# Tokenizer weight spread: two of a tile's four weight pairs by DMA through DRAM instead of TensorE

## The diff under test

For tiles 0 to 14 only the pairs 0 and 1 are spread by TensorE. For pairs 2 and 3 SyncE writes the weight rows of four chunks from `a_sb` to DRAM (four writes of 16 rows of 2 KB), waits for the writes, and reads them back in two loads that repeat each of 8 rows of 8 KB on 8 partitions (64 partitions, 512 KB each) into the new tile `a_far`; `va_mul` takes its last two pairs from there. Tile 15 is spread by TensorE as before. The load of tile t+4 stands behind these transfers of tile t in SyncE's list. To make room, `half_px` holds one half tile instead of two, so the halving of one half waits for the quartering of the half before it.

```diff
@@ -98,7 +98,7 @@
     v_sb = sb("v_sb", [P, 2, NCH, CH])
     qk = sb("qk", [P, NCH, CH])
     va = sb("va", [P, NCH, CH])
-    half_px = sb("half_px", [P, TH, 2, HW])
+    half_px = sb("half_px", [P, TH // 2, 2, HW])
     quarter_px = sb("quarter_px", [P, TH, HW])
     pre1 = sb("pre1", [P, 1024])
     pre2 = sb("pre2", [P, TH, HW])
@@ -108,6 +108,7 @@
     msq = sb("msq", [P, CH])
     rkv = sb("rkv", [P, CH])
     a_sb = sb("a_sb", [P, CH])
+    a_far = sb("a_far", [P, 4, CH])
     mx = sb("mx", [P, 2 * TH])
     sm = sb("sm", [P, 2 * TH])
     rc = sb("rc", [P, 2 * TH])
@@ -142,6 +143,13 @@
         "qk_ready scores scores_scaled scores_max scores_shifted exps exp_sum exp_recip exps_scaled weights "
         "a_spread va_ready halved quartered paired folded attn_out h1_ready")
     done = {n: sem(n) for n in names.split()}
+    far_out, far_in = sem("far_out"), sem("far_in")
+    a_rows = nc.dram_tensor("weights_far", (16, 4 * CH), F32, kind="Internal").ap()
+
+    FAR_LOADS = 16 * 2
+
+    def near(t):
+        return 4 if t == TILES - 1 else 2
 
     LOADS, CENTRED, SELECTED, MASKS, FOLDED = 16 * 6, 8, 28, 33, 7
     zeroed, loaded, masks, scaled, prod, folded, x_top, top_pooled = (sem(n) for n in
@@ -264,13 +272,34 @@
 
     @block.sync
     def _(sp):
-        for t in range(NX, TILES):
-
+        def next_tile(t):
+
+            if not live(t):
+                return
             sp.wait_ge(done["kv_product"], NCH * (t - NX + 1))
             sp.wait_ge(done["moments"], t - NX + 1)
             sp.wait_ge(done["squared"], 4 * (t - NX + 1))
             sp.wait_ge(done["pooled"], t - NX + 1)
             sp.dma_start(x[:, t % NX, :], x_v[t, :, :]).then_inc(x_in[t % NX], 16)
+
+        def spread_far(t):
+
+            sp.wait_ge(done["weights"], 2 * t + 2)
+            if t > 0:
+                sp.wait_ge(far_in, FAR_LOADS * t)
+                sp.wait_ge(done["va_ready"], 4 * t)
+            for n in range(4, NCH):
+                j = ORDER[n]
+                sp.dma_start(a_rows[:, CH * (n - 4):CH * (n - 4) + CH], a_sb[16 * j:16 * j + 16, :]).then_inc(far_out, 16)
+            sp.wait_ge(far_out, 64 * (t + 1))
+            for b in range(2):
+                heads = a_rows[HEADS * b:HEADS * b + HEADS, :].rearrange("q (o n) -> q o n", o=1).broadcast_to([HEADS, HD, 4 * CH])
+                sp.dma_start(a_far[half(1 - b), :, :].rearrange("p i n -> p (i n)"), heads).then_inc(far_in, 16)
+
+        next_tile(NX)
+        for t in range(TILES - 1):
+            spread_far(t)
+            next_tile(t + NX + 1)
 
         loaded = f["is_loaded"]
         slot_free(sp, TILES - 3)
@@ -477,9 +506,9 @@
             pool.wait_ge(x_in[t % NX], 16 * (t // NX + 1))
             v = x[:, t % NX, :].rearrange("p (h s w) -> p h s w", s=S, w=HW)
             s = slice(H2 * h, H2 * h + H2)
-            if t > 1:
-                pool.wait_ge(done["px_quartered"], 2 * (t - 2) + h + 1)
-            g.tensor_tensor(half_px[:, s, :, :], v[:, s, 0:2, :], v[:, s, 2:4, :], ALU.add).then_inc(done["px_halved"], 1)
+            if 2 * (t - 1) + h > 0:
+                pool.wait_ge(done["px_quartered"], 2 * (t - 1) + h)
+            g.tensor_tensor(half_px[:, :, :, :], v[:, s, 0:2, :], v[:, s, 2:4, :], ALU.add).then_inc(done["px_halved"], 1)
 
         def quarter(t, h):
 
@@ -489,7 +518,7 @@
             pool.wait_ge(done["px_halved"], 2 * t + h - 1)
             if t > 1:
                 pool.wait_ge(done["pooled"], t)
-            g.tensor_tensor(quarter_px[:, s, :], half_px[:, s, 0, :], half_px[:, s, 1, :], ALU.add).then_inc(done["px_quartered"], 1)
+            g.tensor_tensor(quarter_px[:, s, :], half_px[:, :, 0, :], half_px[:, :, 1, :], ALU.add).then_inc(done["px_quartered"], 1)
 
         def fold_rows(t, e):
 
@@ -592,13 +621,17 @@
             if not live(t):
                 return
             n = 2 * i
-            v.wait_ge(done["a_spread"], 4 * t + i + 1)
+            if i < near(t):
+                v.wait_ge(done["a_spread"], 2 * t + i + 1)
+            else:
+                v.wait_ge(far_in, FAR_LOADS * (t + 1))
             if n == 0:
                 v.wait_ge(done["v_copied"], NCH * (t + 1))
             if n % 4 == 0 and t > 0:
                 v.wait_ge(done["halved"], 2 * (t - 1) + n // 4 + 1)
             at = slot(n)
-            d.tensor_tensor(va[:, at:at + 3:2, :], b_a[:, :, :], v_sb[:, t % 2, n:n + 2, :], ALU.mult).then_inc(done["va_ready"], 1)
+            spread = b_a[:, :, :] if i < near(t) else a_far[:, 2 * i - 4:2 * i - 2, :]
+            d.tensor_tensor(va[:, at:at + 3:2, :], spread, v_sb[:, t % 2, n:n + 2, :], ALU.mult).then_inc(done["va_ready"], 1)
 
         def kv_var(t):
 
@@ -666,7 +699,8 @@
             v.wait_ge(done["exps_scaled"], t + 1)
             v.wait_ge(done["exp_recip"], t + 1)
             if t > 0:
-                v.wait_ge(done["a_spread"], 4 * t)
+                v.wait_ge(done["a_spread"], 2 * t)
+                v.wait_ge(far_out, 64 * t)
             for h in range(2):
                 d.tensor_tensor(hs(a_sb, h), hs(b_s, h), hb(rc, h), ALU.mult).then_inc(done["weights"], 1)
 
@@ -820,15 +854,16 @@
 
         def spread(t, i):
 
-            if not live(t):
+            if not live(t) or i >= near(t):
                 return
             if i == 0:
                 pe.wait_ge(done["weights"], 2 * t + 2)
-            m = 4 * t + i
-            if m == 0:
+            if t == 0 and i == 0:
                 pe.wait_ge(masks, MASKS)
-            if m > 0:
-                pe.wait_ge(done["va_ready"], m)
+            if i > 0:
+                pe.wait_ge(done["va_ready"], 4 * t + i)
+            elif t > 0:
+                pe.wait_ge(done["va_ready"], 4 * t - 2)
             lo, hi = ORDER[2 * i], ORDER[2 * i + 1]
             mm(b_a[LO, 0, :], e_sw[LO, lo, LO], a_sb[LO, :], start=True, stop=True)
             mm(b_a[HI, 0, :], e_sw[LO, lo, HI], a_sb[LO, :], start=True, stop=True)
```

## The program it belongs to

```python
def tok(features, ...):                      # features (32, 64, 64, 64), all float32
    s = 4                                    # stride: patches of 4x4 pixels, 256 tokens an image
    x = features.reshape(b, c, h, s, w, s)
    reduce_feats = x.mean((3, 5))...         # pooled queries
    unf = ...                                # the 16 pixels of each patch
    q = _ln(reduce_feats) @ Wq.T             # 8 heads of 8 channels
    k, v = split(_ln(unf) @ Wkv.T)
    attn = softmax(einsum('bhpd,bhpnd->bhpn', q * scale, k))
    aggre = einsum('bhpn,bhpnd->bhpd', attn, v)
    return reduce_feats + aggre @ proj_w.T + proj_b
h = tok(x, ...)
h = h + scan(_layernorm(h))                  # a linear recurrence over the tokens
h = h + tree_ffn(_layernorm(h))              # a tree of experts, 8 levels
```

## Where the time went without the edit

| what | before |
|---|---|
| median time of 3 runs | 650.32 us |
| time of the profiled execution | 651.62 us |
| span of the profile | 649.8 us |
| busy over the span: PE, DVE, ACT, POOL | 606.7, 545.8, 460.6, 461.1 us |
| 20 to 305 us: PE, DVE, ACT, POOL busy | 283.21, 256.06, 216.64, 232.33 of 285 us |
| 20 to 305 us: granted clock, DMA share | 1.00, 0.27 |
| `va` (128x1024) on DVE, L601, whole span | 64 times, mean 1220 ns |
| `m_xs` (128x768, both inputs in SBUF) on DVE, L1930 | 96 times, mean 952 ns |
| load of a 2048 KB tile of x, issue to landing | 7.9 us (median) |
| load of a half tile of x, 1024 KB, issue to landing | 6.4 us |
| load of 72 KB of rows (L1903), issue to landing | 1.8 us |

### Profiler output for the unedited kernel

The page is one execution under the profiler, slowest core; times in us unless marked ns, Lnnn a source line. Parts: engine busy times, 40 slices in busy tenths (PEclk is TensorE's granted clock), DMA queues, the critical chain, the costliest instruction groups (busy, mean ns, idle before and its releaser), DMA issues. The chain is left out here.

```text
span 649.8 us, 16806 instructions
## 1 busy us (share of the span) xinstructions
PE 606.7 (93%) x5402; PEld 331.3 (51%) x5402; DVE 545.8 (84%) x991; ACT 460.6 (71%) x934; POOL 461.1 (71%) x451
## 2 busy tenths in 40 slices
PE   3999999999999999997789999998599999999994
PEld 2223333333333333332246666665389898998994
DVE  4489999999999999998757988998899888888882
ACT  3787777877778777773358888887557667667762
POOL 5847988889988898845660466667787666667666
PEclk9999999999999999999789999999899999999998
DMA  8332333333222233000016885111232222222210
GB/s 293 117 137 113 130 130 131 131 130 130 95 84 98 117 131 130 19 2 14 1 40 116 156 140 181 39 36 38 69 93 58 80 64 60 58 58 57 57 32 1
DMA packets 49213, 57.94 MB, mean 89 GB/s; under 512 B 31934, under 2 KB 44710, under 8 KB 46906
## 3 DMA queue, kind: packets, MB, share of 16 engines
q1 hardware_dynamic: 43738, 48.02, 24.6%
q0 software_dynamic: 5120, 6.99, 3.4%
q10 hardware_dynamic: 288, 2.10, 0.9%
HBM read 50.03 MB, written 10.28 MB: 93 GB/s over the span
## 5 line engine op out<-in xcount | busy, mean ns | idle before, releaser
L2058 POOL DMA_INDIRECT out<-orow,m_rows x96 | 107.9, 1124 | 50.8 <-ACT orow L1996 27.2
L819 PE MATMUL s_proj<-x_px,w_kv 64*64 64x512 f32 x256 | 131.6, 606 | 0.0
L816 PE MATMUL s_proj<-x_px,w_kv 64*64 64x512 f32 x256 | 130.9, 603 | 0.4 <-DVE vec L235 0.3
L1930 DVE TENSOR_TENSOR m_xs<-m_rows 128x768 f32<-128x768 f32 x96 | 91.3, 952 | 19.9 <-PE s_proj L2020 13.7
L1200 POOL DMA_INDIRECT rows_by_group<-r_pay,r_slot_i x64 | 68.4, 1069 | 42.0 <-DVE r_slot_i L1529 8.4
L482 POOL TENSOR_TENSOR half_px<-x_px 128x1024 f32<-128x1024 f32 x30 | 71.4, 2379 | 35.1 <-DMA x_px<-in_x 35.1
L503 POOL TENSOR_TENSOR pre<-va 128x1024 f32<-128x1024 f32 x32 | 76.2, 2380 | 25.8 <-DVE va L601 24.1
L585 DVE TENSOR_TENSOR qk<-s_proj,q 128x512 f32<-128x512 f32 x128 | 85.5, 679 | 9.0 <-PE s_proj L819 7.9
L601 DVE TENSOR_TENSOR va<-b_a,v_sb 128x1024 f32<-128x1024 f32 x64 | 78.1, 1220 | 7.4 <-PE b_a L836 7.4
L2038 PE MATMUL s_logits<-m_xsT,m_w_cur 128*64 128x128 f32 x1344 | 84.0, 276 | 0.0
L304 ACT ACTIVATE x_sq<-x_px 128x1024 f32<-128x1024 f32 x64 | 67.1, 1048 | 19.2 <-PE b_x L871 19.2
(11 more groups left out here) (306 smaller groups left out, 1726.6 us busy)
## 6 DMA issues: line engine op xcount, KB each, us to landing
x_px<-in_x SPq DMA_DIRECT2D x15, 2048.0 KB, 7.9
m_rows<-rows_by_group SPq DMA_DIRECT2D x96, 72.0 KB, 1.8
wt<-in_w2T SPq DMA_DIRECT2D x8, 512.0 KB
rows_by_group<-rows_by_group SPq DMA_DIRECT2D x1, 2286.0 KB, 9.4
x_px<-in_x ACTq DMA_DIRECT2D x2, 1024.0 KB, 6.4
out<-orow,m_rows POOLq DMA_INDIRECT x96, 2.4
rows_by_group<-r_pay,r_slot_i POOLq DMA_INDIRECT x64
wt<-in_w2T SPq DMA_DIRECT2D x2, 256.0 KB
```

What stands on the lines that cost most here:

```text
L816: mm(b_k[i][LO, :], w_kv[LO, 0, LO], px(t, j, LO), start=True, stop=True)
L819: mm(b_k[i][HI, :], w_kv[HI, 0, HI], px(t, j, HI), start=True, stop=True).then_inc(done["kv_product"], 1)
L1930: d.tensor_tensor(xs[:, i % RING, :, :], rows[:, i, X0:X0 + C].rearrange("p (o c) -> p o c", o=1).broadcast_to([P, UNITS, C]), rows[:, i, ...
L2058: nc.gpsimd.indirect_dma_start(out_d, bass.IndirectOffsetOnAxis(ap=rows[:, i, ID0:ID0 + 1].bitcast(I32), axis=0), orow[:, i, :], None, bou ...
```

## On the chip

Run time went up by 16.1%.

The kernel got slower: 756.75 us (median of 10 runs, 751.43 to 759.11) against 651.06 us (10 runs, 648.85 to 652.96), a ratio of 1.161 with a 95% interval of 1.158 to 1.165. The prediction was 640 us.

What follows compares the result with a forecast made beforehand. It took TensorE to bound the tokenizer at about 18.15 us a tile, and VectorE after the change at about 17.4; 0.75 us less over some 14.5 tiles gives 11 us, hence 640 us, range 631 to 653.

Steps and rivals of the forecast that it cites:

- The bound is TensorE, so 1.72 us less a tile is worth 0.75: Tokenizer stretch: two pairs off TensorE save it 1.72 us a tile; VectorE then bounds, so a tile gets 0.75 us shorter.
- the whole forecast gain: Over the run: 0.75 us less a tile over some 14.5 tiles, 11 us in all.
- The cost of a pair, 0.86 us: TensorE's spreading: a pair is two passes, one following the other after 0.43 us, so it costs 0.86 us.
- VectorE's work, about 16.6 us a tile: VectorE in the tokenizer: about 16.6 us of work a tile by its busy share, the bound after the change.
- the waits of 0.63 and 0.28: VectorE's waits a tile for the scores' second half (0.63 us) and query statistics (0.28) stay; that for spread pairs (0.35) shrinks.
- The multiply stays at 1220 ns, since both inputs in SBUF cost the same per element: VectorE's multiply by the spread weights: stays near 1220 ns when read from SBUF, as an SBUF-only multiply costs the same per element.
- The row it rested on, 952 ns for 768 elements: The table's SBUF-only multiply, taken to show the same cost per element as VectorE's multiply by the spread weights.
- The data are ready 8 to 9.5 us after the weights and needed after 10.2: DMA way: transfers end 8 to 9.5 us after the weights, VectorE's third pair comes about 10.2 after, 1 to 2 spare.
- 2.2 and 5 to 6.4: DMA way: four small writes land about 2.2 us after the weights; 1 MB of reads takes some 5 to 6.4 us.
- pushed back in the list: Next tile's load, starting some 6 us after the weights, is delayed one or two microseconds; GpSimd passes this on only partly.
- The strongest way to the other side: the repeated reads use the queues badly: Reads land 12 us after the weights, VectorE stands about 1.8 us a tile, kernel ends near 665 us; slower overall 0.20.
- The single half buffer adds little, and GpSimd is not the bound: Halving on GpSimd: the single half buffer adds about 0.1 to 0.2 us a tile to GpSimd, which is not the bound.

## Review

### Why the prediction was wrong

The kernel took 756.75 us where 640 was forecast. The main cause is that the spread weights come back too late: VectorE stands still for 74.2 us over 15 tiles, 4.95 us in each. With the transfers left out after the first tile the kernel took 684.5 us, 72 less. Beside the 74.2 us stand 14.5 us by which 30 multiplies are longer (1704 ns against 1220), and 12.1 us more waiting for TensorE (20.0 against 7.9), whose granted clock has fallen to 0.50 in the pause. Together that is 101 of the 106 us lost. The rest is small: VectorE's other work grew by 1.1 us and its other waits by 4.3 us, none of them by more than 1.2.

**"The bound is TensorE, so 1.72 us less a tile is worth 0.75."** This step failed, and by itself it takes away the whole forecast gain. The cost of a pair, 0.86 us, was right, and so was VectorE's work, about 16.6 us a tile. But with the two pairs left out and nothing put in their place (the last pairs multiplied by what stood in PSUM) the kernel took 652.8 us against 652.0, and tiles stood 18.15 us apart as before. TensorE's busy 100% was time it had to spare: with the pairs gone it waited for VectorE instead, 0.9 and 0.8 us in each tile, which is the 1.72 us. VectorE's list stayed as long as it was, 16.6 us of work and five short waits (0.63, 0.28, 0.23 and two of 0.17 us, 1.48 together). The forecast kept the waits of 0.63 and 0.28 and let the rest shrink; not one did. The likely reason, argued from the lists and not tested, is that pairs 0 and 1, the product behind each wait and the second half of the scores are still all in TensorE's list between them. The forecast's own terms, 16.6, 0.63 and 0.28, also add up to 17.5 us and not 17.4. The Trainium skill warns of the measure, in "Perfetto Trace Analysis", section "Identifying the Most-Contended Engine": matmul busy time is no good measure of how near TensorE is to its limit. The trace agrees that it misleads: busy 18.00 of 18.00 us, and taking 1.72 us away gained nothing.

**"The multiply stays at 1220 ns, since both inputs in SBUF cost the same per element."** This failed too. The row it rested on, 952 ns for 768 elements, comes from a stage where GpSimd does next to no elementwise work. Here GpSimd is busy for nine tenths of a tile, and an operation of either engine waits until the other's is over. With the transfers left out after the first tile the multiply took 1977 ns in the mean and the kernel 684.5 us; with its input back in PSUM it took 1219 ns and the kernel 659.0. So this alone costs 25.5 us, once the data are in time. The Trainium skill, "SBUF — State Buffer", section "Who interferes with whom", states that a VectorE instruction with two SBUF inputs contends with a GpSimd instruction that reads SBUF, that this contention is an exclusive lock, and that VectorE with one SBUF input, outside its two-port modes, does not contend. Both halves agree with these traces, the second by the 1219 ns.

**"The data are ready 8 to 9.5 us after the weights and needed after 10.2."** The need was right (10.3), the landing wrong: VectorE could start on the data 14.0 to 16.4 us after the weights. The forecast's own terms, 2.2 and 5 to 6.4, add up to 7.2 to 8.6 us. The first was mis-sized a little: from the weights to the issue of the reads took 3.0 to 3.9 us and not 2.2, since four writes are issued one after another, about 0.4 us each, before the last one lands. The second was mis-sized by half: the reads took 11.0 to 12.9 us instead of 5 to 6.4. The half-tile load of x, which priced them, keeps 16 DMA engines busy; a read whose slow dimension is 8 rows runs on 8. With the same megabyte read in one piece over sixteen engines the kernel took 700.0 us, 57 less than the change. The Trainium skill, "DMA: Bandwidth & Descriptors", section "Why a DMA increments its semaphore by 16 and not by 1", gives the rule: the number of engines is the largest up to 16 that divides the slowest dimension of both sides, and the lowest-numbered are taken. The trace agrees: a DMA share of 0.50 over 9 us with two such reads in flight, so both are on the same eight. The packets themselves are slow as well: 8 KB takes about 0.6 us in the median, where those of the half-tile load took 0.31. With sixteen engines, 128 different rows in place of 16 repeated ones brought the median back to 0.31 (the mean from about 0.57 to 0.40) and the kernel from 700.0 to 682.3 us. On eight engines, where each moves 16 packets, it should weigh more: at the mean of 0.55 us that the packets took there they are the nine microseconds, at 0.40 they would be 6.4 (an estimate, not run). The tile load beside the reads is the smallest share: with it held back until the weights were there the kernel still took 740.4 us. It was not pushed back in the list, as forecast, but took 13.7 us to land instead of 7.9.

**"The strongest way to the other side: the repeated reads use the queues badly."** That was the right mechanism, given too small a size: 12 us after the weights and 665 us as the end. It became 14 to 16, and it was priced alone, beside a gain that wasn't there and without the longer multiplies.

**"The single half buffer adds little, and GpSimd is not the bound."** This held: the kernel that keeps the single buffer and drops the transfers runs as before, 652.8 us.

What stays open is what slows the packets of the repeated reads: that rows are repeated, or that they were just written.

### What to carry to other kernels

An engine that is busy all the time in the trace is not thereby the bound: look at the other engines' waits for it, and ask of each whether it would become shorter; the surest test is a kernel with the work left out and nothing in its place. Before moving an operand of VectorE from PSUM to SBUF, look at what GpSimd does in the same microseconds. Price a broadcast through DRAM by its slowest dimension and by the whole round trip from the data to the landing, and not by a plain load of the same size.

### What the runs showed of the hardware

- Two reads of 512 KB each, of 8 rows repeated 8 times, kept half of the DMA engines' time busy for about 9 us (share 0.50, 117 GB/s), with nothing beside them; as one read of 16 rows the megabyte ran through in 5.0 to 6.6 us.
- A packet of 8 KB from just written rows, each read eight times over, took 0.54 to 0.63 us in the mean on sixteen engines (median about 0.6), one from distinct rows of the input 0.39 to 0.42 (median 0.31).
- A multiply of 128x1024 float32 with both inputs in SBUF took 1.22 us beside an idle GpSimd and up to 3.41 us beside a working one; GpSimd's 1.28 us operation took 2.25 behind it. The profile shows neither as idle time. With one input in PSUM it took 1.22 us beside a working GpSimd.
- In a pause of TensorE of 6.9 us its granted clock fell from 1.00 to 0.50, and it stayed at 0.50 for the first five microseconds of the work behind it; passes started 0.86 us apart there instead of 0.43.
